# A language-model tower on one core: expert weights loaded ahead, a norm set between balancing rounds, and one early attention step more

## The chip, the cores and the metric

The kernel runs on one core of one Trainium2 chip as a single program. The metric is the device time of one execution in microseconds. A core has TensorE (matrix products, from SBUF into PSUM), VectorE, ScalarE (functions and copies), GpSimd (elementwise work and gathers), SyncE (here it only issues transfers) and 16 DMA engines.

## The reference, cut to what matters

The tower takes 8 sequences of 512 token ids and keeps a stream `h` of 4096 rows by 128. It has eight parts; each adds its output to `h`, and all but the first take the layer norm of `h` as input. The change touches three of them: the balanced experts (L1_ffn), the pairwise attention (L2_attn) and the mixture of experts (L2_ffn) that goes with it. Norms and the other parts are left out here.

```python
def _sinkhorn(logits):                      # L1_ffn; 8 experts
    t = jnp.log(jnp.clip(logits, EPS))
    for _ in range(8):
        t = t - logsumexp(t, axis=-2, keepdims=True)   # over tokens
        t = t - logsumexp(t, axis=-1, keepdims=True)   # over experts
    return jnp.exp(t)
gates = _sinkhorn(x @ gate_weight)
vals, idx = top_k(swapaxes(gates, -1, -2), n // 8)     # each expert takes 64 tokens
# expert output times gate value, set at the token's place (the later expert wins)

k = x @ Wx; q = x @ Wt                      # L2_attn; 64 units
h = tanh(q[:, :, None, :] + k[:, None, :, :] + bt)     # every pair of tokens
e = exp(einsum('bijq,qo->bij', h, Wa) + ba[0])
v = einsum('bij,bjd->bid', e / (sum(e) + EPS), x)

logits = flat @ router_w.T                  # L2_ffn; best 2 of 8 experts
g, u = flat @ w_gate[e], flat @ w_up[e]
y = (silu(g) * u) @ w_down[e]               # weighted by the softmax of the two
```

## The kernel before, in words

The program is a row of layers, each a block in which every engine has a written-out instruction list; engines meet by semaphores, and all meet at a block's end. Two blocks matter.

**Balanced experts** (`retention_and_balanced_experts`, up to 680 us). The 32 tiles of 128 tokens are handled in two halves of 16 (`TILES`). While the experts of the first half's tiles are computed, the second half's gates are balanced in eight rounds (`ITERS`), numbered 0 to 7 here. A round is: TensorE sums the columns (`columns`, L1582), VectorE reduces, takes the reciprocal, multiplies, and does the same for rows (`balance`, L1159 to L1172); the next round's columns wait for the last of these. In between VectorE takes weighted sums of expert outputs into `h` (`summed`, L1225), by the counts `SUMS_AT_...`; a tile has four sums there, ScalarE scales the other four experts' outputs (`scale`, L1382) and GpSimd adds them up (L1069 to L1074). TensorE computes one tile's experts in `expert(n)` (L1616); it waits for the sums of three tiles ahead.

After the rounds VectorE ranks the gates (`ranked`, `selected`), TensorE finds the later experts (`later`, L1595), VectorE weights, TensorE turns the weights (`turn_weights`), and tile 16 can begin.

The pairwise attention is begun in this block. `norm_a` norms the first pair of sequences: statistics (L168) and aggregates (L178, L182) on VectorE, the root on GpSimd (L205), and the scaling into `XN` on VectorE (L189). TensorE turns `XN` (L1692) and makes keys and queries (L1698), ScalarE copies them, and then sixteen early steps (`EARLY`) of the first attention tile are made: in step s ScalarE takes four tanh of 128 by 512 (`early`, L1415) and TensorE four products (L1677) that add up in one PSUM bank. The twelve argument buffers hold three steps. `BEFORE_SECOND` of the steps come before tile 16, the others between the tiles of the second half.

**Pairwise attention and mixture** (from 680 us). There are 16 attention tiles (`COUNT`, `n` in the code) of 32 steps (`CS`), four to each pair of sequences. In a step VectorE adds a query to the keys (L2598), ScalarE takes the tanh in place (L2782; in four biased steps it adds the query itself, L2779), and TensorE takes the products (L2934). A ring of six buffers (`NBUF`) lies between them. The first tile starts at step 16, as its first half was made early. Within tiles 0 and 1 the other three pairs are normed and projected (`project`); `XN` of each pair is also stored by SyncE into `XA` (L2572), which the weighted sum over tokens reads. The expert work of the mixture for tile n-1 is spread over the steps of tile n (`units`): gated products (L2905), up products (L2897) and down products (L2888). They read `wgu` (2 MB) and `wd` (1 MB), which SyncE loads (L2573, L2574) behind all eight stores of `XN`; both loads raise `weights_in`.

On TensorE the wait for them stands ahead of the whole of tile 1:

```python
for n in range(COUNT):
    if n == 1:
        pe.wait_ge(m.loaded["router"], m.landed["router"])
        pe.wait_ge(weights_in, 32)
    iteration(n, (n - 1) // NC_ * (2 * NC_), n % NC_)
```

SyncE's queue before each store of a later pair waits for that pair's norm (`norm.ready`), and VectorE, before it writes `XN` for the next pair, waits until the stores of the last one have landed (`xa_kept`).

## Time and profile before

| | us |
|---|---|
| median of three runs (2163.36 to 2164.18) | 2163.66 |
| the profiled execution | 2163.28 |
| its span in the trace | 2161.5 |
| TensorE busy (share of the span) | 1807.9 (84%) |
| VectorE busy | 1722.7 (80%) |
| ScalarE busy | 1301.3 (60%) |
| GpSimd busy | 289.9 (13%) |

The shares are means over stages with different limits, so they say little on one stage. The page cuts the span into 40 slices of 54 us. ScalarE's row is at 9 tenths from slice 16 to slice 31, which is the pairwise attention; TensorE and VectorE are at 9 there as well. The chain that ended last gives 44% of the span to ScalarE, 33% to its tanh line L2782 alone (22% from KM and 11% from the other buffer), and 5% to "issue", time in which an engine waited for nothing that the profile shows. The largest piece of that kind begins at 717.21 us.

### The profile page before, as it was taken

The numbers are of one execution on the slowest core, as the hardware profiler recorded it, in microseconds if no ns is written. First come the engines' busy times: TensorE is split into PE (matmuls) and PEld (weight loads), VectorE is DVE, ScalarE is ACT, GpSimd is POOL, SyncE is SP. The second block draws the span as 40 slices with busy tenths as digits, with TensorE's granted clock in tenths as the row PEclk, the third lists the DMA queues.
The fourth block names the chain that finished last, engine by engine and source line by source line (L and its number), as shares of the span: only waits on it lengthen the run. The fifth ranks groups of instructions, "written<-read, shape, count | busy, mean of one in ns | idle before, by whom it ended". The sixth has DMA issues, their size and how long they took to land.

```text
span 2161.5 us, 31511 instructions
## 1 busy us (share of the span) xinstructions
PE 1807.9 (84%) x11836; PEld 946.3 (44%) x11836; DVE 1722.7 (80%) x4753; ACT 1301.3 (60%) x1371; POOL 289.9 (13%) x344
## 2 busy tenths in 40 slices
PE   6999998898777589999999999999999989764930
PEld 3566755676422134444434444344434464433610
DVE  3776558687777679999999999999999989893632
ACT  1222122232268699999999999999999821110410
POOL 6000012010332000000000000000000000056046
PEclk9998999897789899999999999999999999976965
DMA  5501000000000200000000000000000010022732
GB/s 162 203 1 40 1 18 7 9 1 1 0 1 28 84 1 1 1 1 1 1 1 1 1 1 1 1 1 1 1 1 1 1 78 1 0 72 74 228 95 77
DMA packets 45800, 64.97 MB, mean 30 GB/s; under 512 B 7744, under 2 KB 35920, under 8 KB 44880
## 3 DMA queue, kind: packets, MB, share of 16 engines
q1 hardware_dynamic: 39472, 48.25, 6.7%
q0 software_dynamic: 6176, 14.71, 2.3%
q8 instruction: 94, 1.54, 0.3%
q14 instruction: 58, 0.48, 0.1%
HBM read 37.77 MB, written 23.07 MB: 28 GB/s over the span
## 4 chain that ended last, share of the span: by engine, by line
ACT 44%; PE 9%; POOL 5%; issue 5%; DVE 4%; DMA 0%; POOLq 0%; DVEq 0%
ACT KM L2782 22%; ACT aa_args_and_rf_wgu L2782 11%; ACT KM L2779 5%; POOL KM L2123 3%; POOL queues L2097 3%; ACT ST L2772 2%; ACT aa_args_and_rf_wgu L2779 2%; PE bank L2414 2%; PE bank_pair L1968 1%; PE bank L2405 1%; PE bank_pair L2426 1%; ACT t512a L2744 1%; DVE big L1858 1%; PE bank L2934 1%; PE bank L2888 1%
## 5 line engine op out<-in xcount | busy, mean ns | idle before, releaser
L2782 ACT ACTIVATE KM<-KM 128x2048 f32<-128x2048 f32 x287 | 557.1, 2045 | 0.0
L2598 DVE TENSOR_SCALAR KM<-big 128x512 f32<-128x512 f32 x1148 | 469.3, 481 | 21.6 <-PE bank L2934 20.8
L2934 PE MATMUL bank<-KM,w_a_wa 128*32 128x512 f32 x2640 | 353.4, 611 | 69.1 <-ACT KM L2782 35.6
L205 POOL TENSOR_TENSOR nrstd<-nrstd,minus_half 128x4 f32<-128x4 f32 (+1 forms) x80 | 78.6, 1004 | 1610.9 <-DVE nrstd L182 1610.7
L2782 ACT ACTIVATE aa_args_and_rf_wgu<-aa_args_and_rf_wgu 128x2048 f32<-128x2048 f32 x145 | 288.7, 2044 | 0.0
L2598 DVE TENSOR_SCALAR aa_args_and_rf_wgu<-big 128x512 f32<-128x512 f32 x580 | 238.1, 481 | 4.2 <-PEq L54 2.9
L2934 PE MATMUL bank<-aa_args_and_rf_wgu,w_a_wa 128*32 128x512 f32 x1328 | 178.7, 614 | 25.1 <-ACT aa_args_and_rf_wgu L2782 12.8
L2888 PEld LDWEIGHTS bank<-rf_wd,ST 128*128 128x128 f32 x992 | 120.4, 191 | 98.2 <-issue 85.7
L2905 PE MATMUL bank_pair<-XT,aa_args_and_rf_wgu 128*128 128x256 f32 x512 | 143.8, 405 | 1.0 <-DVE ST L2673 1.0
L2888 PE MATMUL bank<-rf_wd,ST 128*128 128x128 f32 x992 | 142.8, 287 | 0.4 <-DVE h L2688 0.3
L2897 PE MATMUL bank_pair<-XT,aa_args_and_rf_wgu 128*128 128x256 f32 x512 | 141.9, 400 | 0.0
L2934 PEld LDWEIGHTS bank<-KM,w_a_wa 128*32 128x32 f32 x2640 | 53.4, 108 | 194.8 <-ACT KM L2782 89.8
L2905 PEld LDWEIGHTS bank_pair<-XT,aa_args_and_rf_wgu 128*128 128x128 f32 x512 | 87.8, 190 | 107.8 <-issue 99.0
L2897 PEld LDWEIGHTS bank_pair<-XT,aa_args_and_rf_wgu 128*128 128x128 f32 x512 | 86.9, 189 | 92.2 <-issue 85.5
L2779 ACT ACTIVATE KM<-big 128x512 f32<-128x512 f32 x172 | 115.6, 851 | 0.0
L2673 DVE SCALAR_TENSOR_TENSOR ST<-ST,bank_pair 128x1024 f32<-128x1024 f32 x64 | 77.9, 1218 | 29.7 <-ACT ST L2772 29.7
L2772 ACT ACTIVATE ST<-bank_pair 128x1024 f32<-128x1024 f32 x64 | 73.3, 1146 | 19.8 <-PE bank_pair L2905 19.8
L610 ACT COPY KM<-bank_pair 128x512 f32<-128x512 f32 x32 | 17.2, 593 | 105.9 <-PE bank_pair L770 105.9
L2688 DVE SCALAR_TENSOR_TENSOR h<-bank,rf_w,h 128x128 f32<-128x128 f32 x256 | 77.4, 344 | 1.4 <-PE bank L2888 0.9
L2679 DVE TENSOR_TENSOR ST<-ST,bank_pair 128x1024 f32<-128x1024 f32 x62 | 75.4, 1216 | 1.0 <-PE bank_pair L2897 0.9
L2123 POOL DMA_INDIRECT KM<-results,cc_idx x64 | 60.5, 945 | 102.2 <-DMA results<-KM 83.0
L2220 DVE SCALAR_TENSOR_TENSOR h<-KM,share,h 128x128 f32<-128x128 f32 x64 | 18.4, 347 | 67.4 <-DMA KM<-results,cc_idx 67.3
...
## 6 DMA issues: line engine op xcount, KB each, us to landing
queues<-zeros SPq DMA_DIRECT2D x1, 8192.0 KB, 23.9
...
mf_tv<-in_task_W SPq DMA_DIRECT2D x1, 2048.0 KB, 9.4
la_v<-in_task_W SPq DMA_DIRECT2D x1, 2048.0 KB, 7.9
...
aa_args_and_rf_wgu<-in_wgu SPq DMA_DIRECT2D x1, 2048.0 KB, 8.2
```

Of the source, the lines that this page charges most:

```text
L205: self.nc.gpsimd.tensor_tensor(self.m.nrstd[s][:, 0:self.tiles], self.m.nrstd[s][:, 0:self.tiles], self.m.minus_half[:, 0:self.tiles], ALU ...
L2123: pool.indirect_dma_start(out=BACK[b % 4][:, k, c, :], out_offset=None, in_=m.results, in_offset=bass.IndirectOffsetOnAxis(ap=idx[:, b // ...
L2598: last = nc.vector.tensor_scalar(ARG(n, step)[:, cc, :], KU[:, i * T:(i + 1) * T], q, None, ALU.add)
L2673: nc.vector.scalar_tensor_tensor(TH, TH, 1.0, GATE[:, :, :], ALU.add, ALU.mult).then_inc(a1_sb.sem, 1)
L2688: last = nc.vector.scalar_tensor_tensor(h, OUT(j, v, x)[:, s * D:(s + 1) * D], WT[:, s, e:e + 1], h, ALU.mult, ALU.add)
L2772: nc.scalar.activation(TH, GATE[:, :, :], ACT.Tanh, scale=0.5).then_inc(th_sb.sem, 1)
L2779: last = nc.scalar.activation(ARG(n, step)[:, cc, :], KU[:, i * T:(i + 1) * T], ACT.Tanh, bias=query(n, step, cc))
L2782: last = nc.scalar.activation(ARG(n, step), ARG(n, step), ACT.Tanh)
L2888: last = nc.tensor.matmul(OUT(j, v, x)[:, s * D:(s + 1) * D], AC(j, v)[:, x, o:o + P], wd[:, e, a, :], start=a == 0, stop=a == HB - 1)
L2897: last = nc.tensor.matmul(LIFT[:, x, a * TOK:(a + 1) * TOK], wgu[:, e, 1, a, :], XMT[parity][:, 0:TOK], start=True, stop=True)
L2905: last = nc.tensor.matmul(GATE[:, x, a * TOK:(a + 1) * TOK], wgu[:, e, 0, a, :], XMT[parity][:, 0:TOK], start=True, stop=True)
L2934: last = nc.tensor.matmul(m.bank[g][32 * cc:32 * cc + 32, :], w["a_wa"][:, 30 - 2 * k:62 - 2 * k], ARG(n, step)[:, cc, :], start=k == 0, s ...
```

## The change

It has five parts.

1. SyncE loads `wgu` and `wd` behind the first pair's two stores instead of behind all eight, and TensorE waits for both loads ahead of the first gated product of the mixture instead of ahead of tile 1.
2. `norm_a`'s statistics stand behind round 4 instead of inside round 5, its aggregates earlier inside round 5, and the scaling behind round 5 instead of inside round 6. GpSimd takes the root ahead of tile 9's additions instead of tile 10's.
3. On TensorE the turns of `XN` stand ahead of `expert(13)` instead of behind `expert(14)`. `expert(14)` stands behind the turn of the gates, and early step 0 between it and `expert(15)`.
4. ScalarE scales tile 13 behind the copies of the turned `XN`, and tile 14 behind early step 0.
5. Nine early steps instead of eight stand before tile 16, and seven instead of eight after it; the last follows the last scaling, as before. The selection's product stands behind step 5 instead of step 4.

```diff
--- before.py
+++ after.py
@@ -1025,7 +1025,7 @@
     early_th, early_used = sig("early_th"), sig("early_used")
     EARLY_BUF = [m.big[:, k * T:(k + 1) * T] for k in range(17, 24)] + [m.KM[1][:, 6 + k, :] for k in range(2)] + [m.KM[s][:, k, :] for s, k in ((0, 0), (0, 1), (1, 0))]
     EARLY_ARG = lambda step, cc: EARLY_BUF[step % 3 * 4 + cc]
-    BEFORE_SECOND = 8
+    BEFORE_SECOND = 9
     GT_B, LATER_B, W_B = (lambda h: m.bank[4 * h]), (lambda h: m.bank[1]), (lambda h: m.bank[4 * h])
     E_B = lambda n: (((0, 1), (2, 3), (6, 7))[n % 3] if n < 12 else ((5, 2, 6)[n % 3], (3, 7)[n % 2]) if n < TILES
                      else ((5, 2, 6)[n % 3], (3, 7, 4)[(n - TILES) % 3]))
@@ -1060,7 +1060,7 @@
             norm_b.gpsimd(pool, 2)
             norm_b.gpsimd(pool, 3)
             for n in range(HALVES * TILES):
-                if n == 10:
+                if n == 9:
                     norm_a.gpsimd(pool, 0)
                 b, c = at_tile(n)
                 y, h = YW[n % 4], m.h[:, b * NC_ + c, :]
@@ -1313,12 +1313,12 @@
                     balance(1, k, part)
                     if k + 1 < ITERS:
                         some((SUMS_AT_FIRST if k == 0 else SUMS_AT_LAST if k + 2 == ITERS else SUMS_AT_PART)[part])
-                    if (k, part) == (5, 1):
+                    if (k, part) == (4, 5):
                         dve.wait_ge(out_sb.sem, out_sb.at(2 * NC_ - 1, 1))
                         norm_a.vector_stats(dve, 0, norm.pair(0))
-                    if (k, part) == (5, 4):
+                    if (k, part) == (5, 3):
                         norm_a.vector_aggr(dve, 0)
-                    if (k, part) == (6, 2):
+                    if (k, part) == (5, 5):
                         norm_a.vector_scale(dve, 0, norm.pair(0), XN)
             for r in range(M // 8):
                 ranked(1, r)
@@ -1416,11 +1416,12 @@
                 last.then_inc(early_th.sem, 1)
 
             act.wait_ge(w_sb.sem, w_sb.at(0, 1))
-            for n in range(TILES - 1):
+            for n in range(TILES - 3):
                 scale(n)
             for s in S:
                 act.wait_ge(axt_ps.sem, s + 1)
                 nc.scalar.copy(XT[s][:, :], AB[s][:, :]).then_inc(axt_sb.sem, 1)
+            scale(TILES - 3)
             act.wait_ge(m.loaded["a_bt"], m.landed["a_bt"])
             act.wait_ge(kq_ps.sem, 1)
             nc.scalar.copy(KU0, AB[0][:, :]).then_inc(kq_sb.sem, 1)
@@ -1428,14 +1429,18 @@
             nc.scalar.activation(QU0, AB[1][:, :], ACT.Identity, bias=w["a_bt"][:, 0:1]).then_inc(kq_sb.sem, 1)
             act.wait_ge(kq_sb.sem, 2)
             early(0)
+            scale(TILES - 2)
+            early(1)
             scale(TILES - 1)
-            for step in range(1, BEFORE_SECOND):
+            for step in range(2, BEFORE_SECOND):
                 early(step)
             act.wait_ge(w_sb.sem, w_sb.at(1, 1))
             for n in range(TILES, 2 * TILES, 2):
                 scale(n)
                 scale(n + 1)
-                early(BEFORE_SECOND + (n - TILES) // 2)
+                if n < TILES + 12:
+                    early(BEFORE_SECOND + (n - TILES) // 2)
+            early(EARLY - 1)
 
         @block.tensor
         def _(pe):
@@ -1681,7 +1686,7 @@
             for k in range(ITERS):
                 columns(1, k)
                 for n in (2 * k + 1, 2 * k + 2):
-                    if n < TILES - 1:
+                    if n < TILES - 3:
                         expert(n)
                 if k == ITERS - 2:
                     pe.wait_ge(acc[9 % 2].sem, acc_at(9, SPLIT(9)))
@@ -1691,6 +1696,7 @@
                         for c in range(NC_):
                             last = nc.tensor.transpose(AB[s][:, c * P:(c + 1) * P], XN[s][:, c, :], w["ident"][:, :])
                         last.then_inc(axt_ps.sem, 1)
+                    expert(TILES - 3)
             pe.wait_ge(axt_sb.sem, 2)
             for k, name in enumerate(("a_wx", "a_wt")):
                 pe.wait_ge(m.loaded[name], m.landed[name])
@@ -1698,21 +1704,22 @@
                     last = nc.tensor.matmul(AB[k][T // 8 * s:T // 8 * (s + 1), :], w[name][:, :], XT[s][:, :], start=True, stop=True)
                 last.then_inc(kq_ps.sem, 1)
             turn_gates(1)
+            expert(TILES - 2)
+            early(0)
             expert(TILES - 1)
-            for step in range(5):
+            for step in range(1, 6):
                 early(step)
             later(1)
-            early(5)
+            early(6)
             turn_weights(1)
             expert(TILES)
-            early(6)
+            early(7)
             expert(TILES + 1)
-            early(7)
+            early(8)
             for n in range(TILES + 2, 2 * TILES):
                 expert(n)
                 if n >= TILES + 4 and n % 2 == 0:
                     early(BEFORE_SECOND + (n - TILES - 4) // 2)
-            early(EARLY - 2)
             early(EARLY - 1)
 
 
@@ -2570,8 +2577,9 @@
                     if i:
                         sp.wait_ge(norm.ready.sem, norm.ready.at(i - 1, s + 1))
                     sp.dma_start(XA[:, (2 * i + s) * NC_:(2 * i + s + 1) * NC_, 0:D], XN[s][:, :, :]).then_inc(xa_kept.sem, 16)
-            sp.dma_start(wgu[:, :, :, :, :].rearrange("p e k a f -> p (e k a f)"), m.dram["wgu"]).then_inc(weights_in, 16)
-            sp.dma_start(wd[:, :, :, :].rearrange("p e a d -> p (e a d)"), m.dram["wdown"]).then_inc(weights_in, 16)
+                if i == 0:
+                    sp.dma_start(wgu[:, :, :, :, :].rearrange("p e k a f -> p (e k a f)"), m.dram["wgu"]).then_inc(weights_in, 16)
+                    sp.dma_start(wd[:, :, :, :].rearrange("p e a d -> p (e a d)"), m.dram["wdown"]).then_inc(weights_in, 16)
             mixture_sync(sp)
 
         @block.gpsimd
@@ -2899,6 +2907,8 @@
                             last.then_inc(up_ps.sem, 1)
                     for v in begun(j, step, GATED[x]):
                         e = 2 * v + x
+                        if x == 0 and v == 0 and j == 0:
+                            pe.wait_ge(weights_in, 32)
                         if x == 0 and (v or j):
                             pe.wait_ge(a1_sb.sem, a1_sb.at(j, v))
                         for a in range(HB):
@@ -2954,7 +2964,6 @@
             for n in range(COUNT):
                 if n == 1:
                     pe.wait_ge(m.loaded["router"], m.landed["router"])
-                    pe.wait_ge(weights_in, 32)
                 iteration(n, (n - 1) // NC_ * (2 * NC_), n % NC_)
             iteration(COUNT, (PAIRS - 1) * 2 * NC_, 0, attention=False)
             for step in range(CS):
```

SyncE's queue in the attention block, before and after; `big<-XN` are the stores into `XA`, `aa_args_and_rf_wgu<-in_wgu` and `rf_wd<-in_wdown` the two loads:

```order
L2566 DMA w_c_gate<-in_c_gate 128x64
L2572 DMA big<-XN 128x4x128 x8
L2573 DMA aa_args_and_rf_wgu<-in_wgu 128x4096
L2574 DMA rf_wd<-in_wdown 128x2048
L2061 DMA w_iota<-in_iota 128x64
```

```order
L2573 DMA w_c_gate<-in_c_gate 128x64
L2579 DMA big<-XN 128x4x128 x2
L2581 DMA aa_args_and_rf_wgu<-in_wgu 128x4096
L2582 DMA rf_wd<-in_wdown 128x2048
L2579 DMA big<-XN 128x4x128 x6
L2068 DMA w_iota<-in_iota 128x64
```

Six of the eight stores are now behind the loads.

VectorE around rounds 5 and 6 of the second half, before; `be_colsum` and `be_gates` belong to a round, `h<-bank,be_weights,h` are sums, BN_STATS and XN the norm:

```order
L1159 TENSOR_REDUCE be_colsum<-bank_pair 128x32
L1163 RECIPROCAL be_colsum<-be_colsum 128x32
L1225 SCALAR_TENSOR_TENSOR h<-bank,be_weights,h 128x128 x2
L168 BN_STATS nstat<-h 128x6 x8
L1165 TENSOR_TENSOR be_gates<-be_gates,be_colsum 128x128
...
L1159 TENSOR_REDUCE be_colsum<-bank_pair 128x32
L1163 RECIPROCAL be_colsum<-be_colsum 128x32
L1225 SCALAR_TENSOR_TENSOR h<-bank_pair,be_weights,h 128x128 x2
L1165 TENSOR_TENSOR be_gates<-be_gates,be_colsum 128x128
L189 TENSOR_SCALAR XN<-h,nmv,nrstd 128x128 x8
L1168 TENSOR_REDUCE be_rowsum<-be_gates 128x16
```

The same place now:

```order
L168 BN_STATS nstat<-h 128x6 x8
L1159 TENSOR_REDUCE be_colsum<-bank_pair 128x32
L1163 RECIPROCAL be_colsum<-be_colsum 128x32
L1225 SCALAR_TENSOR_TENSOR h<-bank,be_weights,h 128x128 x2
L1165 TENSOR_TENSOR be_gates<-be_gates,be_colsum 128x128
...
L1225 SCALAR_TENSOR_TENSOR h<-bank_pair,be_weights,h 128x128
L189 TENSOR_SCALAR XN<-h,nmv,nrstd 128x128 x8
L1159 TENSOR_REDUCE be_colsum<-bank_pair 128x32
L1163 RECIPROCAL be_colsum<-be_colsum 128x32
L1225 SCALAR_TENSOR_TENSOR h<-bank_pair,be_weights,h 128x128 x2
L1165 TENSOR_TENSOR be_gates<-be_gates,be_colsum 128x128
L1168 TENSOR_REDUCE be_rowsum<-be_gates 128x16
```

The statistics and the scaling each stand ahead of a round's first reduction (L1159) now, and no longer between its parts.

TensorE from the columns of round 6 (`be_gates,w_ones`) on, before; `w_experts,be_xt` are tiles 13, 14 and 15 (two rows or two products each), `w_a_wx` and `w_a_wt` keys and queries, L1587 the turn of the gates, `w_a_wa` early steps:

```order
L1582 MATMUL bank_pair<-be_gates,w_ones 128x128
L1616 MATMUL bank<-w_experts,be_xt 128x512
L1616 MATMUL bank_pair<-w_experts,be_xt 128x512 x2
L1616 MATMUL bank<-w_experts,be_xt 128x512
L1692 MATMUL bank<-w_ident,XN 128x128 x8
L1582 MATMUL bank_pair<-be_gates,w_ones 128x128
L1698 MATMUL bank<-XT,w_a_wx 64x512 x2
L1698 MATMUL bank<-XT,w_a_wt 64x512 x2
L1587 MATMUL bank_pair<-w_ident,be_gates 32x128 x4
L1616 MATMUL bank_pair<-w_experts,be_xt 128x512 x2
L1677 MATMUL bank<-big,w_a_wa 32x512 x7
```

The same place now, with line numbers of the changed kernel:

```order
L1587 MATMUL bank_pair<-be_gates,w_ones 128x128
L1697 MATMUL bank<-w_ident,XN 128x128 x8
L1621 MATMUL bank<-w_experts,be_xt 128x512
L1621 MATMUL bank_pair<-w_experts,be_xt 128x512
L1587 MATMUL bank_pair<-be_gates,w_ones 128x128
L1704 MATMUL bank<-XT,w_a_wx 64x512 x2
L1704 MATMUL bank<-XT,w_a_wt 64x512 x2
L1592 MATMUL bank_pair<-w_ident,be_gates 32x128 x4
L1621 MATMUL bank_pair<-w_experts,be_xt 128x512
L1621 MATMUL bank<-w_experts,be_xt 128x512
L1682 MATMUL bank<-big,w_a_wa 32x512 x4
```

The eight turns of `XN` passed tiles 13 and 14; tile 14 passed the columns of round 7, the keys and queries and the turn of the gates.

## Rows read from the trace of the kernel before

**Rows 1.** Windows: length; PE, PEld, DVE, ACT, POOL busy; TensorE clock; DMA share; GB/s
```profile
637.00:675.00 38.00, 37.98 (x138) 12.66 (x136) 25.24 (x92) 26.92 (x62) 14.68 (x33) 1.00 0.01 2
724.00:736.00 12.00, 0.18 (x4) 0.21 (x8) 0.34 (x2) 0.00 (x0) 0.00 (x0) 0.50 0.91 333
804.00:869.00 65.00, 61.38 (x414) 27.14 (x414) 62.96 (x166) 65.00 (x53) 0.87 (x1) 1.00 0.00 1
609.00:610.00 1.00, 1.00 (x2) 0.38 (x2) 0.96 (x5) 0.00 (x0) 0.92 (x3) 0.50 0.00 0
```

**Rows 2.** Timeline of TensorE: start us, us, what [idle before <-releaser], tile 1's first steps
```profile
735.82 3.64 PE L2934 MATMUL bank<-KM,w_a_wa 128*32 128x512 f32 x16 [18.61 <-issue]
```

**Rows 3.** Timeline of ScalarE: copies of the second and third pair's keys
```profile
742.46 0.59 ACT L2794 COPY big<-bank_pair 128x512 f32<-128x512 f32 x1 [18.65 <-PE bank_pair L2924]
762.19 0.58 ACT L2794 COPY big<-bank_pair 128x512 f32<-128x512 f32 x1 [0.37 <-PE bank_pair L2924]
```

**Rows 4.** Timeline of SyncE's queue: issues of the stores and the expert weights
```profile
683.77 41.19 SPq L2572 DMA_DIRECT2D big<-XN  x8
725.00 0.64 SPq L2573 DMA_DIRECT2D aa_args_and_rf_wgu<-in_wgu  x1
725.68 0.45 SPq L2574 DMA_DIRECT2D rf_wd<-in_wdown  x1
```

**Rows 5.** The line of the eight stores: issue times and DMA to landing
```profile
L2572 SPq DMA_DIRECT2D big<-XN x8: 593/594/705, 683.8 to 724.4; - x8
DMA to landing us min/median/max: 2.6/2.6/2.9
```

**Rows 6.** DMA issues from 676 to 745 us: KB each, median us to landing
```profile
aa_args_and_rf_wgu<-in_wgu SPq DMA_DIRECT2D x1, 2048.0 KB, 8.2
rf_wd<-in_wdown SPq DMA_DIRECT2D x1, 1024.0 KB, 10.0
w_sw<-in_sw SPq DMA_DIRECT2D x3, 64.0 KB, 7.9
```

**Rows 7.** Timeline of VectorE in the attention: scaling of XN, and the stall
```profile
687.44 2.14 DVE L189 TENSOR_SCALAR XN<-h,nmv,nrstd 128x128 f32<-128x128 f32 x8 [1.70 <-DMA big<-XN]
703.54 2.13 DVE L189 TENSOR_SCALAR XN<-h,nmv,nrstd 128x128 f32<-128x128 f32 x8
737.81 2.59 DVE L2598 TENSOR_SCALAR KM<-big 128x512 f32<-128x512 f32 x6 [13.47 <-PE bank L2934]
```

**Rows 8.** Timeline of VectorE in the Sinkhorn rounds of the second half
```profile
591.96 0.29 DVE L1159 TENSOR_REDUCE be_colsum<-bank_pair 128x32 f32<-128x128 f32 x1 [0.77 <-PE bank_pair L1582]
596.57 0.29 DVE L1159 TENSOR_REDUCE be_colsum<-bank_pair 128x32 f32<-128x128 f32 x1 [0.77 <-PE bank_pair L1582]
603.26 0.29 DVE L1159 TENSOR_REDUCE be_colsum<-bank_pair 128x32 f32<-128x128 f32 x1 [0.90 <-PE bank_pair L1582]
604.74 3.04 DVE L189 TENSOR_SCALAR XN<-h,nmv,nrstd 128x128 f32<-128x128 f32 x8
613.31 0.29 DVE L1159 TENSOR_REDUCE be_colsum<-bank_pair 128x32 f32<-128x128 f32 x1 [2.74 <-PE bank_pair L1582]
614.95 0.29 DVE L1172 TENSOR_TENSOR be_gates<-be_gates,be_rowsum 128x128 f32<-128x128 f32 x1
```

**Rows 9.** Timeline of TensorE: tile 14, columns of round 7, turn of gates, selection
```profile
608.54 2.07 PE L1616 MATMUL bank_pair<-w_experts,be_xt 128*128 128x512 f32 x2 [2.62 <-DVE h L1225]
612.88 0.39 PE L1582 MATMUL bank_pair<-be_gates,w_ones 128*128 128x128 f32 x2
616.24 0.61 PE L1587 MATMUL bank_pair<-w_ident,be_gates 128*32 128x128 f32 x4
633.91 0.62 PE L1595 MATMUL bank<-KM,w_later_expert 128*32 128x512 f32 x1 [2.35 <-DVE KM L1202]
```

**Rows 10.** Timeline of ScalarE: tile 16's scaling and an early step
```profile
638.98 0.62 ACT L1382 ACTIVATE KM<-bank,be_weights 128x128 f32<-128x128 f32 x2 [1.20 <-issue]
642.35 2.55 ACT L1415 ACTIVATE KM<-big 128x512 f32<-128x512 f32 x4
```

## The prediction, made before the result was known

> **What bounds the kernel now.** I read the windows first, then the waits of the engine found busy in them, then the timelines of the queues. In the pairwise attention the steady stretch 804 to 869 us has ScalarE busy 65.00 of 65.00 us, TensorE 61.38 and VectorE 62.96 [rows 1]: ScalarE is the bound there, and a microsecond in which it is idle is a microsecond of the program. Against that, from 724 to 736 us ScalarE, TensorE, VectorE and GpSimd are all still (0.00, 0.18, 0.34 and 0.00 us) while the DMA engines are 0.91 busy at 333 GB/s [rows 1]. The timeline of TensorE shows one idle stretch of 18.61 us that ends at 735.82 [rows 2]; it is put down to "issue", so no engine is named. What ended it is read from the queue: SyncE issued wgu at 725.00 and wdown at 725.68 [rows 4], and wdown took 10.0 us to land [rows 6], so it landed at 735.68, 0.14 us before TensorE went on. The wait is `pe.wait_ge(weights_in, 32)` ahead of tile 1. The weights are late because SyncE issues them behind all eight stores of XN, the last of which waits for the fourth pair's norm [rows 4].
>
> Ahead of that, in the second half of the balanced experts, TensorE is busy 37.98 of 38.00 us from 637 to 675 [rows 1]: it is the bound there. Before 637 the chain is VectorE's: eight Sinkhorn rounds, then the ranking. A round without more takes 4.60 us (591.96 to 596.57) with a gap of 0.77 us ahead of it; round 6 starts 6.69 us after round 5 and round 7 10.05 us after round 6 [rows 8]. The difference is the norm's three pieces and tile 14.
>
> **Weights issued after the first pair's stores.** SyncE issues the first stores at 683.77 [rows 4]; two of them take some 0.9 us, so wgu goes at about 684.7 and wdown at 685.4. With the durations of before (8.2 and 10.0 us [rows 6]) all is in at 695.4, 22 us before TensorE reaches tile 1 at 717.2 (735.82 less 18.61), and the wait itself is moved to tile 1's first gated product, later still. So the stall goes whole. What is late next is ScalarE's own wait: it was idle 18.65 us ahead of the copy of the keys at 742.46, and 0.37 us ahead of the same copy one pair later [rows 3]. That product follows TensorE's third step of tile 1, whose tanh ScalarE has then just done, so 0.37 us comes back: 18.65 - 0.37 = 18.3 us gained. It is passed on whole as long as ScalarE stays the bound; VectorE, with 62.96 us of work in 65, had filled the ring of argument buffers in the stall and now has not, but it was still ahead when the stall caught it: it ran out of free buffers at 724.34 (737.81 less 13.47 idle [rows 7]), half a microsecond after ScalarE ran out of work at 723.81. I take 0 for this and keep 0.5 us.
>
> What the load is moved past: pair 0's stores are ahead of it; VectorE waits for them with 1.70 us idle, until 687.44 [rows 7], and ScalarE follows closely behind VectorE there, so every microsecond by which they land later would be lost but for about half of one. The row nearest is pair 3: its last store was issued at 724.4, directly ahead of wgu at 725.00, and all eight landed in 2.6 to 2.9 us [rows 4, 5]. So 0 is what I take; the other end is the whole load, up to 695.4: 8 us less 0.5. Pair 1's stores are now behind the load. Issued at about 689.6, they cannot land before 695.4; the small loads behind the weights took 7.9 us [rows 6], so some 697.5. VectorE asks for them at 703.54 [rows 7]: 6 us to spare, nothing lost. Pairs 2 and 3 come after.
>
> **The norm in the gaps.** Statistics and aggregates made round 5 longer by 6.69 - 4.60 = 2.09 us. Statistics now stand between rounds 4 and 5, where 0.77 us was idle while TensorE summed the columns: the next start moves from 603.26 to 602.5. The scaling of XN (3.04 us inside round 6 [rows 8]; the same eight took 2.14 us at 687.44 [rows 7]) now stands ahead of round 6, over a gap of 0.90 us: 602.5 + 1.2 to 2.1 = 603.7 to 604.6. GpSimd has had its root done since it is called one tile sooner, and after it two tiles of additions wait, so they again lie beside the scaling. I take 3.04.
> The page SBUF — State Buffer of the Trainium skill, section Who interferes with whom, has VectorE and GpSimd take a shared port pair one at a time, the second one fully blocked; the two durations, 3.04 beside GpSimd's additions and 2.14 without, agree. By it alone round 6 would start at 603.7 if the additions were done and at 604.6 if not.
>
> **TensorE's turns ahead of tile 13.** Before, round 6 held 3.04 us of scaling and tile 14's turn at 608.54 stood ahead of the columns of round 7, which came at 612.88 although VectorE had been idle since 610.57 [rows 8, 9]. Now tiles 13 and 14 are both later: round 6 meets only the turns of XN (1 us) and tile 13. A round with ten sums is 4.60 - 0.77 + 0.5 = 4.4 us. VectorE wants tile 13's first sum 2.7 us into it, at 607.3. Tile 13 starts when XN is turned, about 605.4, and takes 1.9 us at full clock, 3.5 at half: tile 14's first product took 2.07 us after an idle stretch of 2.62, and the granted clock in 609 to 610 was 0.50, the 1.2 GHz level [rows 1, 9]. So the wait is 0 to 1.9 us and round 7 starts between 608.7 and 610.9; by this estimate TensorE is idle for 2 us there ahead of the turns, so I lean to the slow side of the middle, 609.6: 3.7 us sooner than 613.31. Then the key and query products, which stood between round 7 and the turn of the gates (616.24, against round 7's last product at 614.95 to 615.24 [rows 8, 9]), lie beside round 7: another 1.0 us, or 0 if ScalarE's copies are late; I take 0.7.
>
> **Nine early steps.** ScalarE now has two more pieces between the keys and tile 16: tile 14's scaling (1.1 us) and one early step (2.55 us [rows 10], 2.45 where they follow each other). It had 1.20 us to spare ahead of tile 16 [rows 10], begins about 1.2 us sooner against VectorE than before, and tile 16's scaled half is not asked for until tile 17, so 3.6 us fit. But the selection product stands behind early step 5 instead of 4 on TensorE; it came at 633.91 [rows 9]. ScalarE's sixth step ends about as VectorE's selection does: 0 to 1.8 us late, I take 0.7. From tile 16 on TensorE's row is the same length: eight early steps lie between tiles 16 and 31 before and after, and the last one follows the last scaling in both. So moving the steps gains nothing at the end, 0.
>
> Sum of this part: 3.7 + 0.7 - 0.7 = 3.7 us, ends 2.4 + 0 - 1.8 = 0.6 and 4.6 + 1.0 = 5.6. TensorE is the bound from 637 on, so a shift of tile 16 goes to the end of the layer.
>
> **Sum.** 18.3 + 3.7 = 22.0 us. The profiled execution took 2163.28 us (span 2161.5), the median of three runs is 2163.66, 0.4 more. 2163.66 - 22.0 = 2141.7.
>
> **Rivals.**
> A. All of the norm's part comes: tile 13 at full clock, the scaling without GpSimd beside it, 5.6 us. 2163.66 - 23.9 = 2139.8. For it: the clock was at full level for most of the rounds. Against: TensorE idles longer than before ahead of tile 13.
> B. Little of it comes: tile 13 a full slow turn late and the selection late behind step 5, 0.6 us. 2163.66 - 18.9 = 2144.8. For it: the clock row at 0.50.
> C. The load slows pair 0's stores, or VectorE is no longer ahead and starves ScalarE in the first tiles; up to 7.8 us of the 18.3 go. 2149.5 at the end. Against: the stores ahead of wgu landed in at most 2.9 us.
> The page DMA: Bandwidth & Descriptors of the Trainium skill, section Queues, rings and completion order, says that descriptors are consumed in ring order and that an increment lands only after every earlier write of its DMA engine; by that pair 1's stores are signalled after the weights and pair 0's are not held by them. The stores' 2.9 us with weights behind, and the small loads' 7.9 us with weights ahead, agree; were the order shared instead, C would be the case.
> D. Slower: the 18.61 us is not the weights' wait (the trace names no releaser), TensorE meets something else at tile 1, and nothing is gained there; then only the rounds decide, and with tile 13's wait behind the turns 3.5 us instead of 1.9 and the selection 1.8 us late they come to 0.6 - 1.6 = -1.0 us: 2164.7. It decides if tile 1's first step still starts at a fixed delay after the fourth pair's norm. Against: the landing and the restart are 0.14 us apart.
>
> **How the numbers follow.** Forecast 0.60, A 0.17, B 0.13, C 0.07, D 0.03. The likeliest alone spans 2140.3 to 2143.5. The range takes A and B in and cuts the far end of C and all of D: 2139.0 to 2146.5. Under 0.2% (4.3 us) a measurement of this kernel can't be told from no change; only D is there, and half of it I give to slower by more. Faster 0.97, same 0.02, slower 0.01.
>
> **What would show it.** In the changed kernel's profile: no window of the pairwise attention with all engines still; TensorE's first step of tile 1 within 1 us of the turns of the last XN; wdown landed near 695 before its start, counted from the same place; ScalarE's longest wait there under 1 us. VectorE's wait for pair 0's stores unchanged at 1.7 us; if 5 or more, C. In the rounds: round 7 starting 10 to 12.5 us after round 5's start plus statistics instead of 16.7, the XN scaling at about 3.0, a wait of VectorE for tile 13 of up to 2 us, the turn of the gates within 0.3 us of round 7's end, and the selection product not over 1 us behind the selection. If tile 16 comes less than 2 us sooner, B. A gap of 18 us that has moved elsewhere would make the prediction wrong.

## The result, and the profile after

The changed kernel takes 2144.94 us (median of four runs, 2143.02 to 2146.89); the kernel before, run beside it, 2163.92 (2163.36 to 2171.59). The ratio is 0.9907, 95% interval 0.9885 to 0.9928: faster by 0.9%, with an interval that leaves out 1. The forecast was 2141.7 with a range of 2139.0 to 2146.5, so the median lies 3.2 us above the forecast and inside the range. The profiled execution took 2143.02 us with a span of 2141.2, that is 20.3 us less than the span before, and 20.3 is the sum to be explained. It is the fastest of the four executions; the medians lie 19.0 us apart, and the 1.3 us between the two figures is scatter between executions, which no table of stages explains.

The windows of the changed kernel, columns as in [rows 1]:

```profile
712.00:742.00 30.00, 22.14 (x160) 7.36 (x164) 27.17 (x92) 29.17 (x26) 3.37 (x3) 1.00 0.11 30
804.00:869.00 65.00, 61.39 (x414) 26.83 (x413) 62.63 (x165) 65.00 (x53) 0.87 (x1) 1.00 0.00 1
```

No stretch is left in which all engines are still. The steady stretch is as before, ScalarE busy all of 65 us. ScalarE's timeline at the key copy of the second pair, answering [rows 3]:

```profile
721.22 0.59 ACT L2802 COPY big<-bank_pair 128x512 f32<-128x512 f32 x1
```

The copy has no bracket: its engine did not idle, where 18.65 us stood before. The timeline of SyncE's queue, answering [rows 4]:

```profile
681.29 1.38 SPq L2579 DMA_DIRECT2D big<-XN  x2
682.71 0.64 SPq L2581 DMA_DIRECT2D aa_args_and_rf_wgu<-in_wgu  x1
683.40 0.53 SPq L2582 DMA_DIRECT2D rf_wd<-in_wdown  x1
686.30 36.37 SPq L2579 DMA_DIRECT2D big<-XN  x6
```

The DMA issues of the weights (the last number is the median us to landing), answering [rows 6]:

```profile
aa_args_and_rf_wgu<-in_wgu SPq DMA_DIRECT2D x1, 2048.0 KB, 8.0
rf_wd<-in_wdown SPq DMA_DIRECT2D x1, 1024.0 KB, 10.5
```

The source line of the stores, answering [rows 5]:

```profile
DMA to landing us min/median/max: 2.6/2.9/8.5
```

The weights are issued between the first and the second pair's stores and are in at 693.9 (683.40 + 10.5). One store took 8.5 us; by its place it is a store of pair 1, behind the load. Nobody waited for it: the only wait for a store is VectorE's for pair 0's, 1.89 us ahead of the scaling at 685.16.

VectorE's timeline in the rounds, answering [rows 8] (in brackets the idle time ahead of a row and what ended it):

```profile
597.12 0.27 DVE L1159 TENSOR_REDUCE be_colsum<-bank_pair 128x32 f32<-128x128 f32 x1
601.26 3.79 DVE L189 TENSOR_SCALAR XN<-h,nmv,nrstd 128x128 f32<-128x128 f32 x8
604.97 0.28 DVE L1159 TENSOR_REDUCE be_colsum<-bank_pair 128x32 f32<-128x128 f32 x1
609.10 0.35 DVE L1225 SCALAR_TENSOR_TENSOR h<-bank,be_weights,h 128x128 f32<-128x128 f32 x1 [1.59 <-PE bank_pair L1621]
610.86 0.28 DVE L1159 TENSOR_REDUCE be_colsum<-bank_pair 128x32 f32<-128x128 f32 x1
```

TensorE's timeline there and at the selection, answering [rows 9]:

```profile
605.11 1.12 PE L1697 MATMUL bank<-w_ident,XN 128*128 128x128 f32 x4 [1.55 <-DVE XN L189]
606.02 1.92 PE L1621 MATMUL bank<-w_experts,be_xt 128*128 128x512 f32 x2
607.72 1.34 PE L1621 MATMUL bank_pair<-w_experts,be_xt 128*128 128x512 f32 x2
612.88 0.61 PE L1592 MATMUL bank_pair<-w_ident,be_gates 128*32 128x128 f32 x4 [0.82 <-DVE be_gates L1172]
630.58 1.02 PE L1600 MATMUL bank<-KM,w_later_expert 128*32 128x512 f32 x2
```

Rounds 5, 6 and 7 start at 597.12, 604.97 and 610.86; XN's scaling stands ahead of round 6 and takes 3.79 us; inside round 6 VectorE waits 1.59 us for tile 13, whose first two products take 1.92 us where two at full clock take 1.02 (the granted clock from 606 to 608 us is 0.50).

**Counting by stages.** I cut both traces at the same instructions and compare lengths, in us. A stage starts at: r0, r5, r6, r7 the first reduction of rounds 0, 5, 6, 7; tile 16 ready (VectorE's last copy of weights); block (GpSimd's memset that opens the attention); K1, K2, K3 ScalarE's key copies of pairs 1, 2, 3; tanh the first and the last gated tanh.

| stage | before | after | difference |
|---|---|---|---|
| start to r0 | 574.65 | 574.51 | -0.14 |
| r0 to r5 (statistics now in it) | 21.92 | 22.61 | +0.69 |
| r5 to r6 (XN's scaling now in it) | 6.69 | 7.85 | +1.16 |
| r6 to r7 | 10.05 | 5.89 | -4.16 |
| r7 to tile 16 ready | 24.12 | 23.22 | -0.90 |
| tile 16 to block | 42.65 | 43.53 | +0.88 |
| block to K1 | 24.44 | 24.44 | 0 |
| K1 to K2 (the stall) | 37.94 | 19.17 | -18.77 |
| K2 to K3, K3 to first tanh | 38.36 | 37.72 | -0.64 |
| first to last tanh | 976.52 | 976.49 | -0.03 |
| last tanh to end | 404.16 | 405.77 | +1.61 |

From r0 to the first tanh lies all that the edits touch: 206.17 us before, 184.43 after, -21.74. It arrives whole at the end of the layer (976.5 us in both), and 1.61 us are lost later, in a stage that no edit touches. What costs there is one group of sums in the batch attention. It and its window before, each from its own view:

```profile
1845.40 14.00 PE L1968 MATMUL bank_pair<-big,w_ident 128*128 128x512 f32 x32 [3.11 <-DVE big L1858]
```

```profile
1844.00:1852.00 8.00, 6.60 (x16) 3.01 (x17) 8.00 (x8) 0.00 (x0) 0.00 (x0) 1.00 0.00 0
```

The same group, and the windows in which it begins, in the changed kernel:

```profile
1823.48 15.69 PE L1975 MATMUL bank_pair<-big,w_ident 128*128 128x512 f32 x32 [3.11 <-DVE big L1865]
```

```profile
1822.00:1826.00 4.00, 2.52 (x3) 1.17 (x4) 4.00 (x5) 0.00 (x0) 0.00 (x0) 0.69 0.00 0
1826.00:1830.00 4.00, 4.00 (x10) 1.68 (x9) 4.00 (x4) 0.00 (x0) 0.00 (x0) 0.89 0.00 0
```

The same 32 products after the same wait of 3.11 us take 14.00 us at a granted clock of 1.00 and 15.69 us where it was 0.69 and 0.89. Two programs that are alike here meet another clock. The group one chunk earlier was slow in both kernels (15.70 us in the changed one), so it costs nothing in the comparison.

### The profile page after: what moved, and what is told of

Its sections match the earlier page's. It is cut to its first block, busy times and chain, and to the rows that moved or that the text cites. A ratio compares the mean times of both kernels' runs of the same rounds, so it can differ in the third digit from the quotient of the medians.

```text
span 2141.2 us, 31511 instructions
## 1 busy us (share of the span) xinstructions
PE 1805.9 (84%) x11836; PEld 943.8 (44%) x11836; DVE 1722.5 (80%) x4753; ACT 1301.2 (61%) x1371; POOL 290.4 (14%) x344
## 4 chain that ended last, share of the span: by engine, by line
ACT 45%; PE 8%; POOL 6%; issue 5%; DVE 4%; DMA 0%; POOLq 0%; DVEq 0%
ACT KM L2790 22%; ACT aa_args_and_rf_wgu L2790 11%; ACT KM L2787 5%; POOL KM L2130 3%; POOL queues L2104 3%; ACT ST L2780 2%; ACT aa_args_and_rf_wgu L2787 2%; PE bank L2421 2%; PE bank_pair L1975 1%; ACT t512a L2752 1%; PE bank L2412 1%; PE bank_pair L2433 1%; DVE big L1865 1%; PE bank L2896 1%; PE bank_pair L1984 0%
## 5 line engine op out<-in xcount | busy, mean ns | idle before, releaser
L2681 DVE SCALAR_TENSOR_TENSOR ST<-ST,bank_pair 128x1024 f32<-128x1024 f32 x64 | 77.9, 1217 | 30.5 <-ACT ST L2780 30.5
L2780 ACT ACTIVATE ST<-bank_pair 128x1024 f32<-128x1024 f32 x64 | 74.8, 1169 | 19.4 <-PE bank_pair L2915 19.4
L2227 DVE SCALAR_TENSOR_TENSOR h<-KM,share,h 128x128 f32<-128x128 f32 x64 | 18.3, 348 | 67.3 <-DMA KM<-results,cc_idx 67.2
```

What stands on the lines that cost most here:

```text
L2681: nc.vector.scalar_tensor_tensor(TH, TH, 1.0, GATE[:, :, :], ALU.add, ALU.mult).then_inc(a1_sb.sem, 1)
L2780: nc.scalar.activation(TH, GATE[:, :, :], ACT.Tanh, scale=0.5).then_inc(th_sb.sem, 1)
```

## The experiments

My theory at this point: the stall was the weights' and either half of the edit removes it; the norm's part gains about 3 us, less than forecast by what XN's scaling meets of GpSimd and by tile 13's wait; the ninth early step costs 0.88 us; the rest is TensorE's clock. Each kernel is compared by its time and by the lengths of its stages. From r0 to the last tanh these agree within 0.1 us between kernels that are alike there; ahead of r0 and behind the last tanh they do not. Of four kernels (tile 13 first, GpSimd waits, the load ahead of every store, the busy gap) there is a single execution, beside one of the kernel before that took 2175.80 us, so they are read by their stages alone.

### The wait moved, the load not (from the kernel before)

```diff
                         e = 2 * v + x
+                        if x == 0 and v == 0 and j == 0:
+                            pe.wait_ge(weights_in, 32)
...
                 if n == 1:
                     pe.wait_ge(m.loaded["router"], m.landed["router"])
-                    pe.wait_ge(weights_in, 32)
```

> The kernel before with one edit: TensorE's wait for the expert weights stands ahead of the first gated product instead of ahead of tile 1; the loads stay behind all eight stores. Theory (the stall is the wait's place against the landing): the weights still land some 10 us after they are issued at about 725, near 736, and the first gated product comes near 760, so the stall of 18.6 us goes whole: the attention's tiles start 19.4 us sooner than before (18.76 at the copy of the second pair's keys and 0.66 by the first gated product, as in the changed kernel), about 2144 us, give or take 1.7 us of TensorE's clock in the batch attention. Rival 1 (the load's place is what counts, since TensorE meets the weights somewhere anyway): a stall remains ahead of the gated product, gain under 10 us. Rival 2 (the stall is not the weights'): no change, 2163.7 us.

Measured: 2150.73 us (2147.93 to 2155.62), ratio 0.9922, interval 0.9896 to 0.9949. wdown is still issued late, at 727.08, and nobody stalls: K1 to K2 is 19.17 us. From r0 to the first tanh it takes 188.36 us, 17.81 less than before, where 19.4 was expected. The whole time misses the expected 2144 by 6.7 us: besides the 1.6 us just named, the profiled execution is 1.5 us later at r0 and takes 3.9 us longer than before behind the last tanh, where the sums of the batch attention are slow. The part of the stall that does not come back stands one pair later. TensorE's timeline there:

```profile
742.61 1.63 PE L2936 MATMUL bank<-KM,w_a_wa 128*32 128x512 f32 x8 [1.70 <-ACT KM L2782]
744.18 1.97 PE L2926 MATMUL bank_pair<-XT,w_a_wx 128*64 128x512 f32 x4
```

ScalarE's timeline, and the window:

```profile
746.20 0.58 ACT L2794 COPY big<-bank_pair 128x512 f32<-128x512 f32 x1 [1.83 <-PE bank_pair L2926]
```

```profile
744.00:746.00 2.00, 2.00 (x10) 0.59 (x8) 0.00 (x0) 0.36 (x1) 0.00 (x0) 0.50 0.00 0
```

After an idle time of 1.70 us TensorE is granted 0.50 of its clock, its 1.2 GHz level; the keys' products take 1.97 us instead of the 1.08 of full clock, and ScalarE waits 1.83 us for them.

### The load moved, the wait not (from the kernel before)

```diff
                     sp.dma_start(XA[:, ...], XN[s][:, :, :]).then_inc(xa_kept.sem, 16)
-            sp.dma_start(wgu[...], m.dram["wgu"]).then_inc(weights_in, 16)
-            sp.dma_start(wd[...], m.dram["wdown"]).then_inc(weights_in, 16)
+                if i == 0:
+                    sp.dma_start(wgu[...], m.dram["wgu"]).then_inc(weights_in, 16)
+                    sp.dma_start(wd[...], m.dram["wdown"]).then_inc(weights_in, 16)
```

> The kernel before with the other edit alone: the two loads behind the first pair's stores, TensorE's wait still ahead of tile 1. Theory: the weights land at about 696, TensorE asks at 717, nothing waits, and the gain is the same 19.4 us as with the wait moved: about 2144 us. Rival (the wait itself costs, or the later stores behind the load are missed by someone): less than 17 us gained, with a wait of VectorE for the second pair's stores. Rival 2 (not the weights): 2163.7 us.

Measured: 2149.09 us (2147.40 to 2151.46), ratio 0.9920, interval 0.9894 to 0.9946. The stall is gone here too: K1 to K2 is 20.53 us, of which 1.4 us is the same slow turn of the clock, now one pair sooner. TensorE's timeline, then ScalarE's:

```profile
722.13 1.94 PE L2935 MATMUL bank<-aa_args_and_rf_wgu,w_a_wa 128*32 128x512 f32 x8 [1.70 <-ACT aa_args_and_rf_wgu L2783]
```

```profile
725.70 0.59 ACT L2795 COPY big<-bank_pair 128x512 f32<-128x512 f32 x1 [1.24 <-PE bank_pair L2925]
```

From r0 to the first tanh 188.20 us, as in the run before (188.36); the expected 2144 is missed by 5.1 us. Either half is enough; together they do not add up. That also settles that the 18.61 us which the trace put down to "issue" [rows 2] were the weights' wait, since the run before takes that wait from tile 1, and nothing else, and they are gone.

### The norm and the steps, without the weights' part

The changed kernel with the load and the wait put back to their places of before.

> The changed kernel without its first part: loads and wait as before, with the norm, the turns, tile 14 and the nine early steps as changed. Theory: round 7 starts 2.3 us sooner than before, tile 16 3.2 us sooner, and the block ends 2.3 us sooner, as TensorE's last early step runs at half clock after an idle stretch; so 2161.3 us, give or take 1.7 of TensorE's clock in later stages. Rival (the norm's part gives nothing measurable, and all of the gain is the weights'): 2163.7 us, within 0.5.

Measured: 2163.19 us (2158.52 to 2169.86, ten runs) beside 2164.81, ratio 0.9991, interval 0.9974 to 1.0008: no difference that this measurement can tell (expected was 2161.3, with the norm's part at 2.3 us). The stages tell it: r0 to tile 16 takes 59.56 us as in the changed kernel (before 62.78), tile 16 to block 43.53 (before 42.65), and the stall is whole in TensorE's timeline:

```profile
742.41 1.94 PE L2941 MATMUL bank<-KM,w_a_wa 128*32 128x512 f32 x8 [18.69 <-issue]
```

From r0 to the first tanh 203.31 us, 2.86 less than before, which is 0.13%.

### Eight early steps instead of nine

```diff
-    BEFORE_SECOND = 9
+    BEFORE_SECOND = 8
```

with the steps on TensorE and ScalarE behind tile 16 put back to their order of before.

> The changed kernel with its fifth part undone: eight early steps ahead of tile 16 and eight after it, the selection's product behind step 4. Theory (moving the step gains nothing and costs at the end): tile 16 at the same place against the start of round 7 within 0.2 us, and at the end TensorE has the step before the last one to fill the time in which ScalarE makes the last, so it is idle 2.2 us instead of 3.2 and its last step runs at full clock: the block ends 0.9 us sooner than in the changed kernel. Rival (the step was late before tile 16 or among the tiles, so the move pays): tile 16 or the block's end later than in the changed kernel by 0.5 us or more.

Measured: 2144.39 us (2136.76 to 2151.73), ratio 0.9906, interval 0.9875 to 0.9936. Tile 16 to block is 42.66 us, so the 0.88 us are back. But K2 to K3 is now 21.23 us and K3 to the tanh 18.70, 2.2 us more than in the changed kernel: from r0 to the first tanh 185.73, that is 1.3 us slower. TensorE's last early step in the kernel before shows what eight steps do:

```profile
677.63 1.07 PE L1677 MATMUL bank<-big,w_a_wa 128*32 128x512 f32 x8 [2.16 <-ACT big L1415]
```

With eight steps TensorE is idle for 2.16 us ahead of the last one, and that step takes 1.07 us, in this run as in the kernel before. With nine it has one step less to do there and is idle for 3.15 us. How the 0.88 us come of that is read below, with the run that has nine steps and does not pay them.

### Tile 13 ahead of XN's turns

```diff
                 if k == ITERS - 2:
+                    expert(TILES - 3)
                     pe.wait_ge(acc[9 % 2].sem, acc_at(9, SPLIT(9)))
...
                         last.then_inc(axt_ps.sem, 1)
-                    expert(TILES - 3)
```

> The changed kernel with one edit: TensorE takes tile 13 ahead of the turns of XN instead of behind them. Read by stages, as parts of the program that no edit touches differ by several microseconds between executions with TensorE's clock. Theory (round 6 waits 1.59 us for tile 13, which stands behind turns that wait for the scaling of XN): tile 13 is done while VectorE scales, VectorE no longer waits in round 6, and round 7 starts 4.3 us after round 6 instead of 5.89; tile 16 1.6 us sooner after round 5, if ScalarE's copies of XN are still ready for the keys. Rival (tile 13 is late because its banks or sums come late, or the turns behind it make ScalarE's keys late): round 6 no shorter by more than 0.5 us, or the turn of the gates waits instead.

Measured, one execution: 2138.74 us. VectorE's wait for tile 13 is gone and r6 to r7 is 4.20 us instead of 5.89. r7 to tile 16 is 24.87 instead of 23.22: all but 0.04 us is given back. The timeline of TensorE, then of VectorE:

```profile
603.66 1.97 PE L1704 MATMUL bank<-XT,w_a_wx 128*64 128x512 f32 x4
605.42 1.77 PE L1704 MATMUL bank<-XT,w_a_wt 128*64 128x512 f32 x4
```

```profile
607.78 0.68 DVE L1187 COPY KM<-bank_pair 32x512 f32<-32x512 f32 x1 [1.09 <-PE bank_pair L1592]
```

The slow turn of the clock that tile 13 had now falls on the key and query products (granted clock 0.63 and 0.52 in 603 to 605 and 605 to 607 us). It is paid at two places. The products stand ahead of the turn of the gates, and VectorE waits 1.09 us there instead of 0.70; from round 7 to its copy it takes 3.43 us instead of 2.67. And ScalarE, which needs the same products, begins the early steps 1.65 us later after round 7, so early step 5, behind which the selection's product stands on TensorE, is late. TensorE's timeline at step 5, then VectorE's behind the selection:

```profile
624.84 1.06 PE L1682 MATMUL bank<-KM,w_a_wa 128*32 128x512 f32 x8 [0.62 <-ACT KM L1415]
```

```profile
626.86 0.68 DVE L1207 SCALAR_TENSOR_TENSOR KM<-bank,KM 32x512 f32<-32x512 f32 x1 [1.08 <-PE bank L1600]
```

In the changed kernel that wait was 0.20 us. So 0.76 us go at the turn of the gates and 0.88 at the selection. The expectation, tile 16 1.6 us sooner, is missed, and its rival, that ScalarE's keys are late or the turn of the gates waits, is what came. Moving tile 13 removes VectorE's wait in round 6 and gains nothing on balance.

### GpSimd waits until XN is scaled

```diff
                 if n == 9:
                     norm_a.gpsimd(pool, 0)
+                    pool.wait_ge(norm_a.ready.sem, 2)
```

> The changed kernel with one edit: GpSimd, having taken the root, waits for the scaled XN before it goes on with tile 9's additions. Theory (VectorE's scaling and GpSimd's additions take turns at one port): the eight scalings take 2.1 us instead of 3.79 and round 6 starts 6.2 us after round 5 instead of 7.85; of the 1.65 us part is lost again, as tile 13 does not come earlier by more than the turns do. Rival (the scaling is long for another reason, such as the wait for the second root): 3.4 us or more remain. Rival 2 (the held-back additions delay ScalarE's scaling of tile 13 and then tile 14 on TensorE): tile 16 later than in the changed kernel.

Measured, one execution: 2141.92 us. VectorE's timeline at the scaling, then TensorE's at the first two products of tile 13 and at the last early step, then the window around that step:

```profile
603.85 2.13 DVE L189 TENSOR_SCALAR XN<-h,nmv,nrstd 128x128 f32<-128x128 f32 x8
```

```profile
606.53 1.02 PE L1622 MATMUL bank<-w_experts,be_xt 128*128 128x512 f32 x2
...
673.90 1.06 PE L1683 MATMUL bank<-big,w_a_wa 128*32 128x512 f32 x8 [3.16 <-ACT big L1416]
```

```profile
673.60:675.60 2.00, 1.06 (x8) 0.16 (x8) 0.00 (x0) 0.25 (x1) 0.45 (x1) 1.00 0.00 0
```

Without GpSimd's additions beside it the scaling takes 2.13 us instead of 3.79. TensorE's idle stretches ahead of the two groups of turns are 1.02 and 0.30 us instead of 1.43 and 1.55, tile 13 runs at full clock, and VectorE does not wait for it. Expected was that part of the 1.65 us is lost again; instead round 6 is 1.4 us shorter as well. From r5 to tile 16 it takes 33.99 us, 2.97 less than the changed kernel's 36.96. The page SBUF — State Buffer of the Trainium skill, section Who interferes with whom, has the two engines take a shared port pair in turn; the 1.66 us agree.

The last step and its window answer the eight-step run. Compare the same step, in TensorE's timeline, and its window in the changed kernel:

```profile
674.28 1.94 PE L1682 MATMUL bank<-big,w_a_wa 128*32 128x512 f32 x8 [3.15 <-ACT big L1415]
```

```profile
674.00:676.00 2.00, 1.72 (x8) 0.20 (x8) 0.00 (x0) 0.23 (x1) 0.43 (x1) 0.50 0.00 0
```

The same nine steps, the same idle time (3.16 and 3.15 us), and the step takes 1.06 us at clock 1.00 or 1.94 at 0.50: a difference of 0.88. Tile 16 to block is 42.65 us here, with nine steps. So the 0.88 us are a slow turn of the clock. But it goes with the ninth step: in the six kernels with eight steps before tile 16 (the one before among them) TensorE is idle for 2.16 us there, and none pays. In the seven profiled executions with nine it is idle for 3.15 or 3.16 us, and six of them pay; only this one does not. Why it does not is not shown.

The payment goes together with another one pair later. Among the kernels whose stall is gone and whose loads stand in the changed kernel's places, those that pay 0.88 here (the changed kernel, tile 13 first, the busy gap) have K2 to K3 at 19.65, and those that don't (eight steps, this one and the two that combine them) have 21.14 to 21.23 there and 0.6 more up to the tanh. That the one spares the other is a reading of these seven kernels; no run changes the one alone.

### The load ahead of every store

```diff
+            sp.dma_start(wgu[...], m.dram["wgu"]).then_inc(weights_in, 16)
+            sp.dma_start(wd[...], m.dram["wdown"]).then_inc(weights_in, 16)
             for i in range(PAIRS):
```

with the two lines inside the loop taken out.

> The changed kernel with one edit: the two loads stand ahead of the first pair's stores on SyncE's queue, not behind them. This measures the price of being behind the load, which the prediction's case C feared. Theory (the queue is served in order): the stores land when the load has, some 10 us later; VectorE waits for them ahead of scaling the second pair about 10 us instead of 1.9, ScalarE runs dry, and the first copy of keys comes about 8 us later after the block's start than 24.44; about half of the 19 us gained is lost. Rival (transfers of one queue share the DMA engines): the stores land in 5 us or less and under 3 us are lost.

Measured, one execution: 2158.53 us. Block to K1 takes 33.53 us instead of 24.44. VectorE's timeline at its wait for pair 0's stores, then the source line of the stores:

```profile
699.07 1.12 DVE L189 TENSOR_SCALAR XN<-h,nmv,nrstd 128x128 f32<-128x128 f32 x4 [11.22 <-DMA big<-XN]
```

```profile
DMA to landing us min/median/max: 2.6/2.7/11.5
```

That wait of 11.22 us was 1.89 in the changed kernel, 1.70 before [rows 7]. So 9.1 us is what the place of two lines decides, close to the 8 expected: ahead of the first stores the load costs half of what it gains, behind them nothing. The page DMA: Bandwidth & Descriptors of the Trainium skill, section Queues, rings and completion order, has an increment land only after the earlier writes of its DMA engine; the 11.5 us of a store behind the load, beside 2.6 without, agree.

### Products that keep TensorE busy in the batch attention

```diff
                 if c:
                     pe.wait_ge(h_sb.sem, h_sb.at(c - 1, half + 1))
+                    if half == 0:
+                        for _ in range(4):
+                            nc.tensor.matmul(OUT[half][:, :], w["ident"][:, :], m.zeros[:, :], start=True, stop=True)
+                pe.wait_ge(pv.sem, pv.at(c, 4 * half + 4))
```

> The changed kernel with one edit: in the batch attention, while TensorE waits for VectorE's products of the second and third chunk, it takes four products of the identity with zeros into the bank that the sum overwrites; nothing of the result changes. Theory (the 1.67 us lost there against the kernel before is TensorE's clock, which fell to half in the idle 3.1 us): the granted clock stays at 1.00 and the 32 sums of a chunk take 14.0 us in both chunks, not 15.7; the distance between the score products of two chunks falls from 32.2 to about 30.5. Rival (the sums are bound by VectorE's products, or the fillers delay the sums): 32.2 or more.

Measured, one execution: 2148.42 us, with a span of 2146.7 that is longer only ahead of r0 (583.34 us). The added products (four in the code; the profile counts eight) and the sums behind them, on TensorE:

```profile
1796.95 3.60 PE L1974 MATMUL bank_pair<-zeros,w_ident 128*128 128x512 f32 x8
1800.38 13.90 PE L1978 MATMUL bank_pair<-big,w_ident 128*128 128x512 f32 x32
```

The granted clock is 1.00 from 1796 to 1808 us. The sums take 13.90 us instead of 15.69 in both chunks that were slow, the distance from chunk to chunk falls from 32.2 to 30.5 us, and the stretch from the last tanh to the end is 402.44 us, the shortest of all; without these products it lay between 403.87 and 408.03.

### Together: eight steps and GpSimd's wait

The edits of the two runs above, in the changed kernel. It was measured together with the next two, so the three compare directly.

> The changed kernel with eight early steps before tile 16 instead of nine, and GpSimd waiting for the first pair's scaled norm before its next additions. If the two gains are independent (my theory: the first is taken at the end of TensorE's row of tiles, the second in the rounds, on VectorE), from the start of round 5 to tile 16's weights it takes 34.0 us as with the wait alone (the changed kernel 36.96), and from tile 16 to the attention 42.65 instead of 43.53 us: 3.85 us less up to the attention. The first key copies then fall at another phase of the clock, which may give back 1.4 us between the keys of pairs 2 and 3. At the end 2.4 to 3.9 us below the changed kernel in the same job. Rival: the earlier tile 16 finds ScalarE's scaling and steps late, and the stretch from tile 16 on grows by what was gained; then the same time as the changed kernel within 1 us.

Measured: 2139.41 us (2134.55 to 2142.79), ratio 0.9872, interval 0.9854 to 0.9890. In the stages r5 to tile 16 is 33.98 and tile 16 to block 42.65, as in the run with GpSimd's wait alone; r0 to the first tanh is 182.63, also the same. So eight steps add nothing to it, and the 3.86 us (2.98 + 0.88) gained up to the attention become 1.8 by the slow turn that K2 to K3 then has and the 0.6 behind it. Expected were 2.4 to 3.9 us; by the stages it is less.

### The same with the busy gap

> The kernel of the run before, and besides four products of 512 columns on the identity and zeros ahead of each of the two third-sum waits of the batch attention's chunks, so that TensorE is not idle there; their result is overwritten. If the third group of sums is slow because TensorE's clock has dropped in the gap, its 15.7 us become 13.9 and the distances between score products fall from 32.2 to 30.5 us, so 1.7 us for each chunk affected, 1.7 to 3.4 us at the end. Rival: the products themselves take 3.6 us, more than the gap, and ScalarE or VectorE waits for TensorE behind them: same or up to 2 us slower.

Measured: 2138.70 us (2133.66 to 2144.43), ratio 0.9864, interval 0.9846 to 0.9882. The last tanh to the end is 403.46 us beside 404.17 without: 0.7 us, where 1.7 to 3.4 were expected. The run without had only one slow group of sums (15.56 us), the other stood at 14.00 by itself; with the added products both take 13.90. By whole times the two can't be told apart.

### The changed kernel again

> The changed kernel itself, in the same job, so that the two others are compared with it. Stage lengths as in its first run within 0.1 us: 36.96 us from round 5 to tile 16, 43.53 from there to the attention, 19.17 between the keys of pairs 1 and 2. If the stages ahead of the rounds scatter with the clock as in the other runs, its whole time lies between 2140 and 2150 us, beside 2163 to 2166 for the kernel before.

Measured: 2148.02 us (2144.02 to 2151.90), ratio 0.9912, interval 0.9897 to 0.9928. r0 to the first tanh is 184.43 us, to a hundredth as in its first run; its r0 is at 579.52 instead of 574.51. The two kernels above beat it by their medians: no run of it was under 2144.02, no run of the first of them over 2142.79, one of the second at 2144.43. Of the 8.6 us between the medians the stages that the edits touch explain 1.8, in the profiled executions 1.7 more lie behind the last tanh and 4.9 ahead of r0, where the kernels are alike.

The granted clock in the first layers differs between executions. The window 100 to 200 us of the norm-and-steps kernel (r0 at 583.51), then of the eight-step kernel (r0 at 567.36):

```profile
100.00:200.00 100.00, 90.00 (x643) 59.71 (x642) 71.53 (x199) 24.30 (x46) 7.92 (x8) 0.85 0.00 1
```

```profile
100.00:200.00 100.00, 93.96 (x732) 64.07 (x734) 70.86 (x199) 27.16 (x52) 7.93 (x8) 0.90 0.00 1
```

The same program at this place, and in the same 100 us 643 products at 0.85 or 732 at 0.90. But the clock of this window is not the whole of it: the changed kernel had 731 products here in its first profiled execution and 694 in this one, at 0.90 both times, and its own r0 moved by 5.0 us between them. So a difference of 4.9 us ahead of r0 needs no cause in the program. What sets it stays open, and only 1.8 of the 8.6 us are shown to come from the edits.

## Why the prediction was right, and where not

| step | predicted | measured |
|---|---|---|
| weights sooner, wait later | -18.3 | -19.41 (18.77 + 0.64) |
| rounds up to round 7 | -3.7 | -2.31 (+0.69 + 1.16 - 4.16) |
| turn of the gates and selection | -0.7 + 0.7 = 0 | -0.90 |
| nine steps and the end of the block | 0 | +0.88 |
| sum, r0 to first tanh | -22.0 | -21.74 |
| all else | 0 | +1.44 (-0.14 - 0.03 + 1.61) |

The sum up to the first tanh is 0.3 us off, but its four terms are off by 1.1, 1.4, 0.9 and 0.9 us, two each way, and cancel. That the sum is so near is luck; the places and the mechanisms of the two large terms are not.

- **The stall.** Right: the wait and the late issue, shown from both sides by the first two experiments. 0.37 us was expected to be left ahead of the key copy; none was, and 0.6 us more came up to the first tanh: before, ScalarE was idle 0.46 us ahead of it, and is not now. Its wait at pair 3's keys is the same in both, 0.37 and 0.38. VectorE was not caught short: ScalarE had no idle time at 721.22.
- **What the load passes.** Right: pair 0's stores landed as before (VectorE's wait 1.89 us against 1.70), pair 1's in 8.5 us, unseen. Rival C fell; the run with the load ahead of the stores shows how near it was. Rival D fell with the first experiment. (The working puts C's loss at 8 less 0.5 us and the rival at 7.8; nothing hangs on it.)
- **The norm in the gaps.** Right in mechanism, mis-sized. The term "The scaling of XN (3.04 us)" measured 3.79, because at its new place GpSimd's additions stand beside nearly all of it. That line's instructions by tile:

```profile
L189 DVE TENSOR_SCALAR XN<-h,nmv,nrstd x8: 338/607/762, 601.3 to 604.4; 128x128 f32<-128x128 f32 x8
```

Minimum, median and maximum of the eight in ns: the median is 607, near twice the 334 to 340 that all eight take where GpSimd waits. Round 6 began 0.4 us after the late end of my estimate, at 604.97.
- **Tile 13's wait.** 1.59 us, inside the 0 to 1.9, at its slow side, with half clock on its first products as argued. Moving tile 13 away removed the wait, and the same slow turn took as much elsewhere.
- **A slip in the working of round 7.** From its own inputs (round 6 at 603.7 to 604.6, 4.4 us for the round, a wait of 605.4 + 3.5 - 607.3 = 1.6 us at half clock) round 7 starts between 608.1 and 610.6, not 608.7 and 610.9; and 609.6 lies just on the fast side of the middle of what was written (609.8), though the argument leaned to the slow side. Round 7 came at 610.86, the slow end. The sign set for it, 10 to 12.5 us behind round 5's start, failed with it: it came 13.74 us behind. The other signs held, but for the scaling's 3.0 us.
- **The selection.** I had 0.7 us late for it; its product stood at 630.58, right behind VectorE's selection (ended at 630.49), so the gates gave 0.9 us where I had 0.7, and the charge did not come. It came in the run with tile 13 first (0.88 us), where ScalarE's steps were later.
- **"So moving the steps gains nothing at the end, 0."** This step missed: +0.88 us, one early step at half clock after 3.15 us of idleness. I had counted the length of TensorE's row and not that one step less behind tile 31 makes its idle time 3.15 us instead of 2.16, nor the clock that the last product would then meet.
- **What was not foreseen at all:** a stage 1000 us later that the change doesn't touch can come out 1.6 us longer. It explains nearly all of the distance from -22.0 to the -20.3 of the profiled execution.
